# Loading an expert's counts ahead of the waits, copying its last rows later, and taking its first weights by pieces

## What was changed

On ScalarE and VectorE the loop over the experts is turned: the first half-step of an expert (`front(s)`: the gate's SiLU, the hidden product, the split of the next rows) stood at the end of the turn before and now stands at the head of its own, behind the loads of the counts. ScalarE also loads the count of the expert before there. On GpSimd the turn begins with the loads for the next expert, then the last output's rows and a gather, then the first outputs of the next expert; the row list of the last tile is copied to a fixed column, which makes three small copies for each expert. `last_rows` is called behind the eviction of the hidden values and not before the output's, and TensorE waits for it before the down product that overwrites its bank. The first product of an expert waits for one piece of the split weights at every third matmul and not for four pieces at its start. TensorE's first turn is taken out of its loop.

```diff
--- before.py
+++ after.py
@@ -648,42 +648,32 @@
             def more_steps_of(e):
                 return pool.value_load(meta[0:1, e, 1:2], min_val=1, max_val=CH - 1)
 
-            def copy_rows(e, half):
-                if isinstance(e, int) and e == E:
-                    return
-                pool.tensor_copy(to_cur[:, half, :], rows_to[:, bass.ds(e * CH, CH)]).then_inc(idx_copied, 1)
+            def copy_rows(e, half, more_steps):
+                pool.tensor_copy(to_cur[:, half, 0:CH - 1], rows_to[:, bass.ds(e * CH, CH - 1)]).then_inc(idx_copied, 1)
+                pool.tensor_copy(to_cur[:, half, CH - 1:CH], rows_to[:, bass.ds(e * CH + more_steps, 1)]).then_inc(idx_copied, 1)
                 width = CH if not isinstance(e, int) or e < E - 2 else 2 * (E - 1 - e)
                 if width:
                     pool.tensor_copy(from_cur[:, half, 0:width], rows_from[:, bass.ds((e + 1) * CH + 2, width)]).then_inc(idx_copied, 1)
 
-            def expert(e, half):
+            def before_of(e):
+                return pool.value_load(meta[0:1, e, 0:1], min_val=SF * CH - 1, max_val=(SF + E) * CH)
+
+            def first_rows(e, half, before, more_steps, next_more):
                 fixed = isinstance(e, int)
                 two_more, one_more = not fixed or e < E - 2, not fixed or e < E - 1
-                before = pool.value_load(meta[0:1, e, 0:1], min_val=SF * CH - 1, max_val=(SF + E) * CH)
-                more_steps = more_steps_of(e)
-                next_more = more_steps_of(e + 1) if one_more else None
-                following = before + more_steps
-                pool_wait(idx_copied, 2 * e + 2 if one_more else 2 * e + 1)
-                if not fixed or e:
-                    pool_wait(orow_stored[LAST], 16 * e)
+                pool_wait(idx_copied, 3 * e + (3 if one_more else 2))
 
                 def common(tiles):
                     for c, buf in zip(range(tiles), (FIRST, MID1, MID2)):
                         pool_wait(orow_ready, before + (c + 2))
                         add_rows(buf, to_cur[:, half, c:c + 1])
                     if one_more:
-                        pool_wait(xt_done, following + 3)
+                        pool_wait(xt_done, before + (tiles + 3))
                         if two_more:
                             gather(0, from_cur[:, half, 2:3])
                         extra_gathers(next_more, from_cur[:, half, 0:2])
                         pool_wait(rows_in[1], 16 * (e + 2))
-                        copy_rows(e + 1, 1 - half)
-                    pool_wait(orow_ready, following + 2)
-                    add_rows(LAST, to_cur[:, half, tiles:tiles + 1])
-                    if two_more:
-                        pool_wait(xt_done, following + 4)
-                        gather(1, from_cur[:, half, 3:4])
-                    pool_wait(orow_stored[FIRST], 16 * (e + 1))
+                        copy_rows(e + 1, 1 - half, next_more)
                     for c, buf in zip(range(1, tiles), (MID1, MID2)):
                         pool_wait(orow_stored[buf], 16 * (extra_before(pool, e, c + 1) + 1))
 
@@ -695,23 +685,37 @@
                 with pool.Else():
                     common(1)
 
+            def last_rows(e, half):
+                two_more, one_more = not isinstance(e, int) or e < E - 2, not isinstance(e, int) or e < E - 1
+                before_next = before_of(e + 1)
+                more_steps = more_steps_of(e + 1) if one_more else None
+                next_more = more_steps_of(e + 2) if two_more else None
+                pool_wait(orow_ready, before_next + 1)
+                add_rows(LAST, to_cur[:, half, CH - 1:CH])
+                if two_more:
+                    pool_wait(xt_done, before_next + 3)
+                    gather(1, from_cur[:, half, 3:4])
+                pool_wait(orow_stored[FIRST], 16 * (e + 1))
+                pool_wait(orow_stored[LAST], 16 * (e + 1))
+                return before_next, more_steps, next_more
+
             for c in range(2):
                 pool_wait(xt_done, (SF - 1) * CH + c + 1)
                 gather(c, rows_from[:, c:c + 1])
-            copy_rows(0, 0)
+            first_more = more_steps_of(0)
+            copy_rows(0, 0, first_more)
             pool_wait(xt_done, SF * CH)
-            extra_gathers(more_steps_of(0), rows_from[:, 2:CH])
+            extra_gathers(first_more, rows_from[:, 2:CH])
             for c in range(2):
                 pool_wait(xt_done, SF * CH + c + 1)
                 gather(c, rows_from[:, CH + c:CH + c + 1])
-            expert(0, 0)
+            first_rows(0, 0, SF * CH - 1, first_more, more_steps_of(1))
             with pool.Fori(0, (E - 4) // 2) as pair:
-                expert(pair * 2 + 1, 1)
-                expert(pair * 2 + 2, 0)
-            expert(E - 3, 1)
-            expert(E - 2, 0)
-            expert(E - 1, 1)
-            before = pool.value_load(meta[0:1, E, 0:1], min_val=SF * CH - 1, max_val=(SF + E) * CH)
+                first_rows(pair * 2 + 1, 1, *last_rows(pair * 2, 0))
+                first_rows(pair * 2 + 2, 0, *last_rows(pair * 2 + 1, 1))
+            for e in range(E - 4, E - 1):
+                first_rows(e + 1, (e + 1) % 2, *last_rows(e, e % 2))
+            before, _, _ = last_rows(E - 1, 1)
 
             for g in OV_ORDER:
                 for tile in range(CH * g, CH * g + CH):
@@ -916,10 +920,12 @@
                     yield x_hi[:, c, :], lo, False, False
                     yield x_lo[:, c, :], hi, False, c == n - 1
 
-            def step_gate_up(k, w):
+            def step_gate_up(k, w, split=None):
 
                 wait(pe, xTs_ready, k + 1)
-                for xT, cols, start, stop in split_parts(xT_hi, xT_lo, 0, KC):
+                for i, (xT, cols, start, stop) in enumerate(split_parts(xT_hi, xT_lo, 0, KC)):
+                    if split is not None and i % 3 == 0:
+                        pe.wait_ge(w_split, split - PIECES + (i // 3 + 1))
                     mm = pe.matmul(psG1, xT, w[:, cols], start=start, stop=stop)
                 mm.then_inc(g1_done, 1)
 
@@ -959,8 +965,7 @@
 
             def first_product(k, e):
                 w, split = weights(e)
-                pe.wait_ge(w_split, split - PIECES + PIECES1)
-                step_gate_up(k, w)
+                step_gate_up(k, w, split)
 
             def shared(k, nxt, w_before=None):
 
@@ -969,13 +974,15 @@
                     step_gate_up(k, w)
                 rest(k, k - 1, nxt, w)
 
-            def expert(e, last):
+            def expert(e, first, last):
 
                 before, s, more_steps = steps_of(pe, e)
                 w, split = weights(e)
                 w_before = wsplit[:, e % 2, :]
                 rest(s, before, (1, e + 1), w_before)
                 step_gate_up(s + 1, w)
+                if not first:
+                    pe.wait_ge(last_ready, e)
                 with pe.If(more_steps > 1):
                     rest(s + 1, s, (2, extra_before(pe, e, 2) + 1), w, split)
                     step_gate_up(s + 2, w)
@@ -1008,6 +1015,8 @@
                 before, k, _ = steps_of(pe, E)
                 w, split = weights(E)
                 for i in range(SR):
+                    if i == 1:
+                        pe.wait_ge(last_ready, E)
                     nxt = ((i + 1) % CH, (i + 1) // CH + SF + 1, rows_shared) if i + 1 < SR else None
                     rest(k + i, before + i, nxt, w if i else wsplit[:, E % 2, :], None if i == 0 else split)
                     if i + 1 < SR:
@@ -1046,9 +1055,10 @@
                     pe.transpose(psP[:, 0, 1, :], table[:, :, 1], ident[:, :]).then_inc(tabT_ps, 1)
             pe.wait_ge(meta_ready, 1)
             first_product(SF * CH, 0)
-            with pe.Fori(0, E - 1) as e:
-                expert(e, False)
-            expert(E - 1, True)
+            expert(0, True, False)
+            with pe.Fori(1, E - 1) as e:
+                expert(e, False, False)
+            expert(E - 1, False, True)
             rear()
 
         @block.scalar
@@ -1233,18 +1243,19 @@
                     if not (isinstance(k, int) and k == 0):
                         act.wait_ge(g2_done, k)
                 else:
-                    if buf == LAST:
-                        last_rows(k_before, stored)
                     out_rows(k_before, buf, stored, column)
                 act.wait_ge(ht_done, k + 1)
                 act.activation(hidT_hi[:, :, :], psHT, ACT.Copy).then_inc(hhi_done, 1)
+                if buf == LAST:
+                    last_rows(k_before, stored)
                 for i in pieces:
                     weights_hi(split, i)
 
             def expert(e, first, last):
 
                 before, s, more_steps = steps_of(act, e)
-
+                before_steps = None if first else act.value_load(meta[0:1, e - 1, 1:2], min_val=1, max_val=CH - 1)
+                front(s)
 
                 f = e + 2
                 if last:
@@ -1255,7 +1266,6 @@
 
```

(4 more changed lines are left out.)

## The computation

```python
C = 2 * N // E                       # N = 2048*4 entries, E = 32: 512 slots an expert
buf = zeros((E, C, H)).at[sorted_eid, pos].set(x[tok], mode='drop')
gu = einsum('ech,ehf->ecf', buf, w13)          # w13: (32, 512, 512)
g, u = split(gu, 2, axis=-1)
eo = einsum('eci,eih->ech', silu(g) * u, w2)   # w2: (32, 256, 512)
out_slots = eo[sorted_eid, pos]
routed = zeros_like(x).at[tok].add(out_slots * flat_w[order][:, None])
shared = silu(x @ shared_gate_w) * (x @ shared_up_w) @ shared_down_w
out = residual + (routed + shared)
```

## Where the time went without the edit

| what | value |
|---|---|
| median of 3 runs | 1123.16 us (1121.87 to 1128.41) |
| the profiled execution | 1123.49 us, its span 1121.8 us |
| TensorE matmul busy | 956.3 us (85%) |
| VectorE, ScalarE, GpSimd busy | 660.5, 605.3, 463.6 us |
| DMA moved | 132.30 MB, mean 118 GB/s |
| granted TensorE clock, mean | 0.95 |

### Profiler output for the unedited kernel

One profiled execution on the slowest core, in us unless ns is written; L12 is line 12 of the kernel. 1 busy time (PEld: TensorE's weight loads), 2 busy tenths in 40 slices (PEclk: granted clock), 3 DMA queues, 4 the chain that ended last, 5 costly groups with the idle time before them and its releaser, 6 DMA issues. The chain is left out here.

```text
span 1121.8 us, 21016 instructions
## 1 busy us (share of the span) xinstructions
PE 956.3 (85%) x5258; PEld 722.3 (64%) x5259; DVE 660.5 (59%) x1478; ACT 605.3 (54%) x1515; POOL 463.6 (41%) x478
## 2 busy tenths in 40 slices
PE   5768999899898987689897788969889777998998
PEld 5546667666666665467675566757667556776775
DVE  2468788878888866658444444444443544454536
ACT  2357677767676765333354554555545554555631
POOL 3514233545455540250343434444334434443444
PEclk9969899999999997789898999999999999999999
DMA  7351000000000001345467766676766666767565
GB/s 259 128 187 63 2 2 19 11 10 21 1 20 1 20 2 38 103 94 123 118 153 187 190 173 184 164 200 170 170 189 150 183 170 177 186 155 196 112 174 212
DMA packets 66828, 132.30 MB, mean 118 GB/s; under 512 B 7640, under 2 KB 9688, under 8 KB 66768
## 3 DMA queue, kind: packets, MB, share of 16 engines
q1 hardware_dynamic: 45152, 86.34, 23.3%
q0 software_dynamic: 21616, 45.24, 20.0%
HBM read 95.38 MB, written 36.18 MB: 117 GB/s over the span
## 5 line engine op out<-in xcount | busy, mean ns | idle before, releaser
L923 PE MATMUL psS<-wsplit,xT_hi 128*128 (+1 forms) x808 | 267.9, 413 | 18.5 <-DVE wsplit L1589 16.9
L634 POOL DMA_INDIRECT sum_rows<-orow,to_cur x85 | 134.6, 1584 | 285.0 <-ACT orow L1214 198.9
L923 PEld LDWEIGHTS psS<-wsplit,xT_hi 128*128 128x128 f32 x808 | 149.9, 194 | 60.4 <-issue 27.7
L923 PE MATMUL psS<-wsplit,xT_lo 128*128 (+1 forms) x404 | 161.1, 399 | 0.0
L1589 DVE TENSOR_TENSOR wsplit<-wbuf,wsplit (+1 forms) x204 | 131.8, 686 | 34.1 <-ACT wsplit L1194 33.8
L938 PE MATMUL psS<-wsplit,hidT_hi 128*128 (+1 forms) x404 | 142.7, 436 | 2.0 <-DVE hidT_lo L1643 1.9
L1140 ACT ACTIVATE probs<-psS,nmax 128x256 f32<-128x256 f32 x256 | 117.8, 480 | 27.6 <-DVE nmax L1493 27.6
L1643 DVE TENSOR_TENSOR hidT_lo<-psS,hidT_hi 128x256 fp32r<-128x256 f32 x101 | 42.6, 422 | 131.1 <-ACT hidT_hi L1240 130.4
L1194 ACT ACTIVATE wsplit<-wbuf (+1 forms) x204 | 117.9, 633 | 0.0
L728 PE MATMUL psS<-ident,xrows 128*128 128x128 f32 x404 | 66.4, 289 | 57.4 <-DMA xrows<-xn_scratch,from_cur 51.6
L1224 ACT ACTIVATE sg<-psS 128x256 f32<-128x256 f32 x101 | 38.6, 382 | 138.8 <-PE psS L923 138.8
(11 more groups left out here) (199 smaller groups left out, 1804.4 us busy)
## 6 DMA issues: line engine op xcount, KB each, us to landing
wbuf<-in_L_ffn_w SPq DMA_DIRECT2D x32, 1024.0 KB, 6.0
wbuf<-in_L_ffn_w SPq DMA_DIRECT2D x32, 512.0 KB, 8.1
sum_rows<-xn SPq DMA_DIRECT2D x10, 512.0 KB, 10.8
x_all<-in_x SPq DMA_DIRECT2D x8, 512.0 KB, 3.5
xn_scratch<-xn SPq DMA_DIRECT2D x16, 256.0 KB, 2.0
xrows<-xn_scratch SPq DMA_DIRECT2D x16, 256.0 KB, 4.4
wbuf<-sum_rows SPq DMA_DIRECT2D x8, 512.0 KB, 7.8
out_rows<-x_all SPq DMA_DIRECT2D x16, 256.0 KB, 2.3
```

Source lines behind the costliest of these rows:

```text
L634: pool.indirect_dma_start(out=sum_d, out_offset=bass.IndirectOffsetOnAxis(ap=rows, axis=0), in_=orow[:, buf, :], in_offset=None, compute_o ...
L923: mm = pe.matmul(psG1, xT, w[:, cols], start=start, stop=stop)
```

## A guess before measuring

The prediction took TensorE as the busiest engine in the experts' stage, with small waits for gathered rows and split weights. Gains of 8 + 12 - 4, about 16 us, gave 1107 us, range 1088 to 1123.

## Timing with the edit

Change in run time: +1.7%.

The changed kernel took 1140.31 us (median of 4 runs, 1139.48 to 1145.82) against 1124.24 us for the kernel before in the same comparison: ratio 1.0169, 95% interval 1.0134 to 1.0205. It is slower by 1.7%. The profiled execution took 1139.93 us, its span 1138.1 us.

What follows compares the result with a forecast made beforehand.

Steps and rivals of the forecast that it cites:

- the gathers that come right behind a last output start about 1 us earlier: GpSimd's gathers behind an expert's last output: half of 25 waits of TensorE shortened by 1 us each, 12 us less.
- an extra copy of 0.2 us: GpSimd, one more small copy for each expert: costs 0.2 us, off the path.
- little of the 3.35 us in issue between gather and next add would be won: GpSimd between gather and next store: 3.35 us in issue, little won, as the next store waits 5.4 us for landing.
- The waits by pieces, 8 us: TensorE's first product of an expert: the wait for split weights, some 17 us over 32 experts, goes; half counted, 8 us.
- the hand-over to the gathered rows: TensorE: where the next wait is for gathered rows started from an earlier output, time won on split weights is only handed on.
- The earlier output, 12 us less 4 handed on: Last output evicted 1.5 to 2 us earlier on ScalarE: 12 us less waiting for gathered rows, 4 handed to waits behind transfers.
- the 16 us forecast: The whole gain forecast for the change: 8 + 12 - 4, about 16 us.
- The way to a loss that the prediction named: Earlier weight loads collide with gathers, each landing about 1 us later, 32 x 1 less 16: 1139 us; slower by over 1%, 0.06.

## Looking back

### Why the prediction was wrong

It forecast 1107 us, 1.4% faster; the kernel became 1.7% slower, 1140.31 us for 1124.24 us.

**The main cause of the outcome** is in GpSimd's new order, which the prediction passed over. When the loop was turned, the waits for an expert's middle outputs to land came to stand ahead of the add of its last output, and the loads of the next counts behind these waits and still ahead of that add. Landing and loads then run one after the other before an output that has long been evicted can be sent: in experts of three steps the last add starts 4.98 us after its eviction, 0.80 us before the change, and up to 3.4 us of that lie between the landing and the add. The gather of a later expert's second rows is issued right behind this add, and where the next expert has two steps only, TensorE stands for it: three such turns, from one expert's last eviction to the next one's, took 20.1 us for 12.4 us each.

GpSimd's new program alone made the kernel before 1.61% slower; the whole rest of the change made it 0.41% faster (interval 0.8% faster to none). With only the waits moved ahead of the last add in the kernel before, it stayed level (ratio 1.0000), and the add started 1.0 us after the landing. With three loads put between these waits and the add, it lost 1.5% (ratio 1.0153), and 2.6 us passed after the landing. In the changed kernel, with the loads put in front of the waits, the loss was gone (ratio 0.9999), and 1.1 us passed after the landing for 3.4 us. Loads without such a wait ahead of them, in experts of two steps, left the add where it was, 0.82 us after its eviction.

**The step that failed** is this one: "the gathers that come right behind a last output start about 1 us earlier". What it rests on was right: the output is evicted earlier, 2.3 us after TensorE began to transpose the rows of that step (725.05 to 727.33) for 4.4 us before (721.45 to 725.82). But the gather behind it was issued 8.2 us after that eviction began (727.33 to 735.56) and not 3.4 us (725.82 to 729.19). The step took for granted that GpSimd would be ready, since it had stood idle for that output. That was true only of the old order. The prediction named one cost of GpSimd's new program, an extra copy of 0.2 us, and put its new order at nothing. The diff showed the waits at the end of the first function and the loads at the head of the second; their place in the program, what must end ahead of each issue, wasn't walked through on GpSimd.

**That little of the 3.35 us in issue between gather and next add would be won**, because the next add still waits for the last one to land, held: around the last output of one expert of three steps the two adds are 6.48 us apart in the changed kernel (733.29 to 739.77) and were 5.93 us apart before (727.30 to 733.23).

**The waits by pieces, 8 us.** The mechanism was seen, the size was off: taken alone they won nothing (ratio 1.001). TensorE's wait for split weights, 16.9 us, went to none. In its place its wait for gathered rows rose by 10 us, to 61.5 us, other idle time by some 5 us, and the matmuls themselves took 4.4 us more at a lower granted clock (0.93 for 0.96 in the experts' stage). The prediction named the hand-over to the gathered rows and counted half of the time as won all the same.

**The earlier output, 12 us less 4 handed on.** This term wasn't far off where GpSimd's program stays as it was. With GpSimd's program as before, the kernel with the waits by pieces, the turned loops and the later copy of the last rows took 1116.67 us, and the waits by pieces alone 1125.36 us, so loops and copy were worth 8.7 us on top of the pieces, for the 8 us forecast. The outputs did go out at once (their adds 0.85 to 0.93 us after the eviction), and TensorE's wait for gathered rows was 57.2 us, above the 51.6 us before but below the 61.5 us of the pieces alone. Against the kernel before, all this came to 0.4%, some 4.6 us of 1120.58, for the 16 us forecast, since the pieces gave nothing. The changed kernel lost this gain, and more, through GpSimd's order.

**The way to a loss that the prediction named**, weight loads that collide with the gathers, would have given 1139 us, the time measured, by another cause. The gathers' landings did get longer (4.5 us to 5.9 us), but they are as long with GpSimd's program as before (5.6 us), and that kernel was no slower.

**Open** is the rest of what GpSimd's new program costs. With the waits put behind the last add the changed kernel is 0.45% slower than the kernel before, with the loads in front of the waits it is level, and with the old GpSimd program 0.4% faster. Taking two of the three loads from ahead of the last add as well, with the waits behind it, didn't help (1.0048 for 1.0045). In their profiled executions these two kernels were granted a lower clock, 0.93 and 0.94 between 570 and 1080 us for 0.96 before, and their matmuls took 5.3 and 10.6 us more than the 956.3 us before. Why isn't shown. The third copy for each expert, the longer landings and the end of the branch weren't tried alone.

The Trainium skill, in DMA: Bandwidth & Descriptors, section "Latency and other measured facts", gives `tensor_load` a floor of about 600 ns. Taking the loads of counts for such loads, the runs come out a little below it: three of them put between wait and add moved the add from 1.0 to 2.6 us after the landing, about 0.5 us each. The measurement decides.

### What to carry to other kernels

When a loop is turned or loads are hoisted on an engine that issues for others, write down for each issue what now stands ahead of it in the program, waits and register loads both; a wait that was free behind the issue and loads that were free inside idle time can both become its price when they come to stand in series ahead of it. Where a wait can be long, put the register loads in front of it and not behind it; here that took the time from landing to issue from 3.4 to 1.1 us. An engine that showed much idle time "waiting for an output" has it only in that order. And a wait removed on the busiest engine may be worth nothing where the next wait is fed by something that doesn't start earlier: here 16.9 us of it went and the time stayed.

### What the runs showed of the hardware

An indirect DMA that adds 256 KB of rows to DRAM took a median of 4.9 us from issue to landing in the kernel before and 5.7 us in the changed one (600 to 1000 us), there between 4.5 and 8.8 us. An add on GpSimd that had to wait for an earlier one to land started 1.0 to 1.2 us after the landing, where nothing else stood between. Three register loads between that wait and the add cost 1.6 us more, which the profile shows under no instruction, only as "issue". After TensorE had stood idle for 7.35 us, its granted clock was 0.50 for the next 3.7 us, and a pair of matmuls took 1.20 us for 0.73.
